# Turning the softmax maxima with a 32x32 block transposition, and a small Exp behind a square root

**Trace summary.** One profiled execution on the slowest core, in us unless ns is written; L12 is line 12 of the kernel. 1 busy time (PEld: TensorE's weight loads), 2 busy tenths in 40 slices (PEclk: granted clock), 3 DMA queues, 4 the chain that ended last, 5 costly groups with the idle time before them and its releaser, 6 DMA issues.

```text
span 2727.7 us, 43785 instructions
## 1 busy us (share of the span) xinstructions
PE 2631.3 (96%) x11136; PEld 1432.5 (53%) x11136; DVE 2051.3 (75%) x2056; ACT 1664.7 (61%) x2948; POOL 1865.0 (68%) x790
## 2 busy tenths in 40 slices
PE   7999999989999999999999999999999999999995
PEld 5888888754444444444444444444444444444441
DVE  6555555568888888888888888888888788888885
ACT  4333333245666666666666666666666666666664
POOL 1000000047888888888888888888888888888882
PEclk9999999989999999999999999999999999999998
DMA  7666666522333333333333333333333333333332
GB/s 256 221 230 228 226 227 231 179 78 75 92 95 94 94 94 97 100 98 102 94 100 96 94 94 94 94 99 100 97 97 96 97 96 96 97 95 94 94 95 71
DMA packets 215444, 327.80 MB, mean 120 GB/s; under 512 B 83248, under 2 KB 135600, under 8 KB 215408
## 3 DMA queue, kind: packets, MB, share of 16 engines
q1 hardware_dynamic: 215408, 327.36, 40.6%
HBM read 190.65 MB, written 101.97 MB: 107 GB/s over the span
## 4 chain that ended last, share of the span: by engine, by line
PE 73%; issue 3%; ACT 2%; DMA 1%; DVE 0%; POOL 0%; ACTq 0%; SPq 0%; POOLq 0%; DVEq 0%
PE pv L840 34%; PE qk_max L138 19%; PE score L828 17%; PE qk_max L854 2%; ACT probs L911 1%; PE qk_max L145 1%; ACT L911 0%; DMA recip<-recip_rows 0%; DMA recip_rows<-recip_m 0%; ACTq L910 0%; POOL sq L1113 0%; POOLq L650 0%; SPq L779 0%; POOL mean_ L1112 0%; DMA v_sb_<-v_rows 0%
## 5 line engine op out<-in xcount | busy, mean ns | idle before, releaser
L911 ACT ACTIVATE probs<-score 128x512 f32<-128x512 f32 x2048 | 1069.0, 601 | 533.8 <-PE score L828 523.4
L154 DVE TENSOR_REDUCE negmax<-qk_max 128x1 f32<-128x1024 f32 x1024 | 1195.2, 1213 | 257.9 <-PE qk_max L138 257.9
L840 PE MATMUL pv<-probs,vv_sb 128*64 128x512 f32 x4096 | 963.4, 602 | 0.0
L1095 POOL TENSOR_TENSOR last<-last,probs 128x1024 f32<-128x1024 f32 x378 | 900.4, 2382 | 45.1 <-ACT probs L911 19.0
L1091 POOL TENSOR_TENSOR last<-probs 128x1024 f32<-128x1024 f32 x126 | 299.1, 2374 | 747.7 <-ACT probs L911 747.7
L138 PE MATMUL qk_max<-k_sb,q_sb 97*128 97x512 f32 x2048 | 704.6, 425 | 9.9 <-PEq L206 6.8
L828 PE MATMUL score<-q_sb,k_sb 99*128 99x512 f32 x2048 | 674.0, 405 | 36.0 <-ACT probs L911 36.0
L840 PEld LDWEIGHTS pv<-probs,vv_sb 128*64 128x64 f32 x4096 | 259.7, 136 | 484.8 <-issue 413.2
L138 PEld LDWEIGHTS qk_max<-k_sb,q_sb 97*128 97x128 f32 x2048 | 340.9, 189 | 304.8 <-issue 214.5
L828 PEld LDWEIGHTS score<-q_sb,k_sb 99*128 99x128 f32 x2048 | 386.1, 189 | 213.7 <-ACT probs L911 136.9
L995 DVE TENSOR_REDUCE first<-probs 128x512 f32<-128x1536 f32 x256 | 486.7, 1902 | 0.3 <-ACT probs L911 0.3
(11 more groups left out here) (70 smaller groups left out, 1755.3 us busy)
## 6 DMA issues: line engine op xcount, KB each, us to landing
q_sb<-q_hi SPq DMA_DIRECT2D x256, 128.0 KB
k_sb<-k_hi SPq DMA_DIRECT2D x256, 128.0 KB
raw<-x SPq DMA_DIRECT2D x32, 512.0 KB, 7.0
raw<-kv SPq DMA_DIRECT2D x32, 512.0 KB, 3.3
q_hi<-out_hi SPq DMA_DIRECT2D x32, 512.0 KB, 2.7
q_lo<-out_lo SPq DMA_DIRECT2D x32, 512.0 KB, 4.0
k_hi<-out_hi SPq DMA_DIRECT2D x32, 512.0 KB, 2.7
k_lo<-out_lo SPq DMA_DIRECT2D x32, 512.0 KB, 3.6
```

The costliest lines, as they stand in the source:

```text
L154: dve.tensor_reduce(self.negmax[:, j % 2, n:n + 1], self.qk_max[:, (n + 1) % 2, :, :], AX_XY, ALU.max, negate=True).then_inc(self.max_take ...
L840: mm = pe.matmul(pv[64 * half:64 * half + 64, :], vv_sb[:, j, kt, :], probs[:, j % 2, kt, cols], start=(kt == 0), stop=(kt == KT - 1))
L911: act.activation(probs[:, j % 2, kt, cols], score[:, bank_of(i), :], ACT.Exp, scale=SCALE).then_inc(probs_ready, 1)
L1095: pool.tensor_tensor(last5[:, :], last5[:, :], probs[:, j % 2, kt, :], ALU.add).then_inc(last_added, 1)
```

**Old kernel.**

| what | value |
|---|---|
| median of 3 runs | 2730.78 us |
| profiled execution: time, span | 2729.55 us, 2727.7 us |
| mean granted TensorE clock | 0.993 |
| busy share: TensorE, VectorE, ScalarE, GpSimd | 96%, 75%, 61%, 68% |
| chain that ended last: TensorE | 73% |
| VectorE idle before the first maximum of a head, entering heads 1, 2, 3 and the next group's head 0 | 2.50, 0.61, 0.62, 1.20 us |
| ScalarE: loads of an activation table in `exp` (line 911), in `root` (line 945) | 31 of 1.283 us, 31 of 1.283 us |

**Reference program.**

```python
q = einsum('oc,bct->bot', Wq, x) + bq;  k, v likewise from ctx_2048
attn = softmax(einsum('bhqd,bhdk->bhqk', q * 32 ** -0.5, k), over k, masked)
mean = einsum('bhqk,bhkd->bhqd', attn, v)
ex2  = einsum('bhqk,bhkd->bhqd', attn, v * v)
std  = sqrt(relu(ex2 - mean * mean))
xn   = (x - mean_over_t) / sqrt(relu(var_over_t) + 1e-5), masked
out  = (xn * std + mean) * mask
```

**Patch.** The maxima of a head stay in one 128x32 tile. At the end of the last phase, VectorE makes the high part, the low part (two small reductions) and one 32x32 block transposition, for the head two ahead. TensorE's `turn`, the identity matrix, and the waits for them are gone, and so is the exception in the order of tile 4. The rows go to `q_sb` in four DMAs instead of two. Behind the square root ScalarE takes the Exp of one column into a tile that nobody reads.

```diff
     def load_maxrow(self, sp, g, j):
-        for n in range(2):
-            sp.dma_start(self.q_sb[self.MAX_ROW + n:self.MAX_ROW + n + 1, s, :]...,
-                         self.negmax_rows[:, n, :].bitcast(F32)).then_inc(self.maxrow_in[s], 16)
+        for b in range(P // self.HD):
+            to = self.q_sb[self.MAX_ROW:self.ROWS, s, :].bitcast(F32).rearrange("a (n b c) -> a n b c", ...)
+            sp.dma_start(to[:, :, b, :], self.turned[b * self.HD:b * self.HD + 2 * self.KT, :]
+                         ).then_inc(self.maxrow_in[s], 16)
-    def turn(self, pe, g, j, jobs):
-        pe.wait_ge(self.max_taken, jobs)
-        pe.transpose(self.qk_max[0:self.KT, self.TURN_PAIR, 0, 0:P], self.negmax[:, j % 2, :],
-                     self.ident[:, :]).then_inc(self.turned, 1)
     def take_rows(self, dve, g, j):
-        dve.wait_ge(self.turned, head + 1)
-        dve.tensor_copy(self.negmax_rows[:, 0, :], turned).then_inc(self.rows_hi, 1)
-        dve.wait_ge(self.rows_hi, head + 1)
-        dve.tensor_tensor(self.negmax_rows[:, 1, :], turned, self.negmax_rows[:, 0, :].bitcast(F32),
-                          ALU.subtract).then_inc(self.rows_done, 1)
+        dve.wait_ge(self.max_taken, self.JOBS * (head + 1))
+        dve.tensor_reduce(self.maxima[:, HI:HI + KT].bitcast(F32R), self.maxima[:, MAX:MAX + KT]...,
+                          AX_X, ALU.max, negate=True).then_inc(self.parts_done, 1)
+        dve.wait_ge(self.parts_done, 2 * head + 1)
+        dve.tensor_reduce(self.maxima[:, LO:LO + KT].bitcast(F32R), self.maxima[:, :]...[:, :, 0:3:2],
+                          AX_X, ALU.add, negate=True).then_inc(self.parts_done, 1)
+        dve.wait_ge(self.parts_done, 2 * head + 2)
...
+        dve.transpose(self.turned[:, :], self.maxima[:, :]).then_inc(self.rows_done, 1)
     # TensorE, attend
-                        if p == 1 and has_head(g, j + 1):
-                            mx.turn(pe, g, j + 1, ...)
                         for kt in TILES[p]:
-                            if kt == 4:
-                                scores(g, j, kt, 0)
                             if has_head(g, j + 2):
-                                if kt == 4:
-                                    pe.wait_ge(mx.rows_done, head + 2)
                                 mx.max_job(pe, g, j + 2, kt)
-                            if kt != 4:
-                                scores(g, j, kt, 0)
-                            scores(g, j, kt, 1)
+                            for half in range(2):
+                                scores(g, j, kt, half)
     # ScalarE, attend
                 act.activation(std, sq[:, :], ACT.Sqrt).then_inc(std_done, 1)
+                act.activation(table[:, :], ones[:, 0:1], ACT.Exp).then_inc(table_back, 1)
     # VectorE, attend
-                        if p == 1 and has_head(g, j + 1):
-                            mx.take_rows(dve, g, j + 1)
                         if has_head(g, j + 2):
                             for n in TILES[p]:
                                 mx.take_max(dve, g, j + 2, n)
+                            if p == PHASES - 1:
+                                mx.take_rows(dve, g, j + 2)
                         if p:
                             add_first(g, j, p - 1)
```

More of the change, by code:

```diff
@@ L59 @@
     JOBS = 8
-    SUM_PAIR, TURN_PAIR = 0, 1
+    SUM_PAIR = 0
+    HI, LO, MAX = 0, 8, 16
     def __init__(self, nc, ctx, T, scratch):
@@ L65, in __init__ @@
         self.scratch = scratch
+        self.nc = nc
         def sb(name, shape, dt):
@@ L78, in __init__ @@
         self.k_sb = sb("k_sb", [P, GH, T], F32R)
-        self.negmax = sb("negmax", [P, 2, self.KT], F32)
-        self.negmax_rows = sb("negmax_rows", [self.KT, 2, P], F32R)
+        self.maxima = sb("maxima", [P, self.HD], F32)
+        self.turned = sb("turned", [P, self.HD], F32)
         self.ones = sb("ones", [P, self.HD], F32)
-        self.ident = sb("ident", [P, P], F32)
         self.qk_max = psum("qk_max", [P, 2, 2, self.QH])
@@ L86, in __init__ @@
         self.ones_done = sem("ones_done")
-        self.ident_in = sem("ident_in")
         self.qk_in = [sem(f"qk_in{i}") for i in range(GH)]
@@ L91, in __init__ @@
         self.max_taken = sem("max_taken")
-        self.turned = sem("turned")
-        self.rows_hi = sem("rows_hi")
+        self.maxima_clear = sem("maxima_clear")
+        self.parts_done = sem("parts_done")
         self.rows_done = sem("rows_done")
@@ L104, in constants @@
         pool.memset(self.ones[:, :], 1.0).then_inc(self.ones_done, 1)
+        pool.memset(self.maxima[:, :], 0.0).then_inc(self.maxima_clear, 1)
     def load_qk(self, sp, g, j):
@@ L123, in load_maxrow @@
         sp.wait_ge(self.rows_done, 4 * g + j + 1)
-        for n in range(2):
-            sp.dma_start(self.q_sb[self.MAX_ROW + n:self.MAX_ROW + n + 1, s, :].bitcast(F32).rearrange(
-                             "a (t q) -> a t q", q=P),
-                         self.negmax_rows[:, n, :].bitcast(F32)
+        for b in range(P // self.HD):
+            to = self.q_sb[self.MAX_ROW:self.ROWS, s, :].bitcast(F32).rearrange("a (n b c) -> a n b c", b=P // self.HD,
+                                                                               c=self.HD)
+            sp.dma_start(to[:, :, b, :], self.turned[b * self.HD:b * self.HD + 2 * self.KT, :]
                          ).then_inc(self.maxrow_in[s], 16)
@@ L152, in take_max @@
         if n == 0:
-            wait(dve, self.turned, head - 1)
-        dve.tensor_reduce(self.negmax[:, j % 2, n:n + 1], self.qk_max[:, (n + 1) % 2, :, :], AX_XY, ALU.max,
-                          negate=True).then_inc(self.max_taken, 1)
+            wait(dve, self.rows_done, head)
+        dve.tensor_reduce(self.maxima[:, self.MAX + n:self.MAX + n + 1], self.qk_max[:, (n + 1) % 2, :, :], AX_XY,
+                          ALU.max).then_inc(self.max_taken, 1)
     def take_rows(self, dve, g, j):
-        head = 4 * g + j
-        turned = self.qk_max[0:self.KT, self.TURN_PAIR, 0, 0:P]
-        dve.wait_ge(self.turned, head + 1)
-        if j:
-            dve.wait_ge(self.maxrow_in[j - 1], 32 * (g + 1))
-        dve.tensor_copy(self.negmax_rows[:, 0, :], turned).then_inc(self.rows_hi, 1)
-        dve.wait_ge(self.rows_hi, head + 1)
-        dve.tensor_tensor(self.negmax_rows[:, 1, :], turned, self.negmax_rows[:, 0, :].bitcast(F32),
-                          ALU.subtract).then_inc(self.rows_done, 1)
+        head, KT = 4 * g + j, self.KT
+        dve.wait_ge(self.max_taken, self.JOBS * (head + 1))
+        dve.tensor_reduce(self.maxima[:, self.HI:self.HI + KT].bitcast(F32R),
+                          self.maxima[:, self.MAX:self.MAX + KT].rearrange("p (n o) -> p n o", o=1),
+                          AX_X, ALU.max, negate=True).then_inc(self.parts_done, 1)
+        dve.wait_ge(self.parts_done, 2 * head + 1)
+        with self.nc.allow_low_precision(reason="the low part of a float32r pair"):
+            dve.tensor_reduce(self.maxima[:, self.LO:self.LO + KT].bitcast(F32R),
+                              self.maxima[:, :].rearrange("p (t n) -> p n t", n=KT)[:, :, 0:3:2],
+                              AX_X, ALU.add, negate=True).then_inc(self.parts_done, 1)
+        dve.wait_ge(self.parts_done, 2 * head + 2)
+        if not (isinstance(head, int) and head == 0):
+            last = j - 1
+            dve.wait_ge(self.maxrow_in[last % self.GH], 64 * (g + last // self.GH + 1))
+        dve.transpose(self.turned[:, :], self.maxima[:, :]).then_inc(self.rows_done, 1)
 TILES_PER_GROUP = 64
@@ L185, in before_in_bank, with project @@
     return at
-def project(nc, x, kv, mask, wqT, bq, wkT, bk, wvT, bv, ident_in, scratch, norm_ab, mx):
+def project(nc, x, kv, mask, wqT, bq, wkT, bk, wvT, bv, scratch, norm_ab, mx):
     B, C, T = x.shape
@@ L200, in project @@
     TPB = 2 * TILES + TT
-    MAX0, TURN0, ROWS0, MAX1 = 2, 11, 11, 12
+    MAX0, ROWS0, MAX1, ROWS1 = 2, 11, 12, 21
     assert TPB % BANKS == 0 and CT == 4 and NH == 2
@@ L332, in _ @@
             load_w(2, wvT)
-            sp.dma_start(mx.ident[:, :], ident_in).then_inc(mx.ident_in, 16)
             def body(b, first=False, last=False):
@@ L525, in first_heads @@
             def first_heads(t):
+                if t == MAX0:
+                    dve.wait_ge(mx.maxima_clear, 1)
                 if MAX0 <= t < MAX0 + mx.KT:
@@ L530, in first_heads @@
                     mx.take_rows(dve, 0, 0)
+                if t == ROWS1:
+                    mx.take_rows(dve, 0, 1)
                 if MAX1 <= t < MAX1 + mx.KT:
@@ L597, in first_heads @@
                     mx.max_job(pe, 0, 0, t - MAX0)
-                if t == TURN0:
-                    pe.wait_ge(mx.ident_in, 16)
-                    mx.turn(pe, 0, 0, mx.JOBS)
                 if MAX1 <= t < MAX1 + mx.KT:
-                    if t == MAX1:
-                        pe.wait_ge(mx.rows_done, 1)
                     mx.max_job(pe, 0, 1, t - MAX1)
@@ L679, in attend @@
         ab = sb("ab", [P, 2], F32)
```

(14 more changed lines are left out.)

**Forecast.** TensorE, in order, was taken to wait in each phase for ScalarE's exponentials and, for the third maximum job, VectorE's first maximum. 2731 - 13 - 5 + 9 gave about 2722 us, between 2708 and 2740.

**Outcome.** Faster: a run takes 1.2% less time than it did.

The kernel after took 2699.16 us, the median of 4 runs (2697.62 to 2699.47), beside 2730.67 us for the kernel before: a ratio of 0.9883, 95% interval 0.9866 to 0.9900, so 31.5 us less. The forecast was 2722 us, between 2708 and 2740: the direction was right, the size was not.

The account below looks back on a forecast made before the run.

Parts of the forecast that it names:

- 13 less for the Exp: Behind the root on ScalarE: the Exp moves a table load into idle time, 0.45 us for each of some 30 groups.
- 5 less for the turn and the two VectorE instructions behind it: Start of phase 1: without VectorE's two small instructions, 0.04 us a head over 128 heads, 5 us less.
- 9 more for the new VectorE work at the end of a head: Two of four head boundaries in a group can't hide about 0.75 us; first maximum 0.14 us late, 64 times.
- The mechanism of the Exp: ScalarE behind the root: load and short Exp fill 1514.5 to 1516.0, copies follow, exponentials start near 1517.2 instead of 1517.74.
- the term of 0.45 us a group: Gain from the Exp behind the root in each of some 30 groups, 13 us less in all.
- a wait that the prediction had named: After the Exp, the sums leave PSUM later and hold up the next maximum job; gain taken as 0.45 us a group.
- The step behind it: At head boundaries TensorE already waits for the first maximum, so its 0.14 us of lateness counts 64 times, 9 us more.
- the strongest way to a slower kernel: VectorE's three instructions take 1.3 us, two boundaries a group lose 0.7 us, 45 us; near 2758 us. Slower by over 0.2%: 0.18.
- the turn itself frees little: TensorE, phase 1: the turn is shown as 0.27 us, but the next matmul starts 0.03 us behind it.
- the prediction's 0.04 us: Gain a head from removing VectorE's two small instructions at the start of phase 1; 128 heads, 5 us less.

**Why the direction was right and the size wrong.**

The kernel became 31.5 us faster (2730.67 to 2699.16 us); the forecast was 9 us, as the sum of 13 less for the Exp, 5 less for the turn and the two VectorE instructions behind it, and 9 more for the new VectorE work at the end of a head. The first term was too small, and the last one, which measured nothing, should not have been there. The main cause is the one-column Exp behind the square root: alone it made the kernel before 20 us faster (2731.46 to 2711.39 us), by cutting one phase in each group of four heads from 4.11 to 3.41 us. The moved maxima alone made 13 us (2718.11 us), 9 of them in the looped groups.

- **The mechanism of the Exp was right, its size was not.** The prediction said that the load of the exponential's table, 1.28 us, stood between the copying of the sums and exponentials whose scores were waiting, and that the Exp moves it into idle time. The timeline shows that. The step that failed is the term of 0.45 us a group, which measured 0.71 us. It took the small Exp and the two copies one behind the other by their lengths, 0.2 + 0.6 + 0.6 us, but on ScalarE they overlapped: the next instruction started 0.11 us behind the Exp and about 0.5 us behind each copy, and the two copies took 1.07 us together. So exponentials begin 0.90 us earlier in the phase, not 0.54. Of that, 0.71 us arrived: the sums leave PSUM later, and the second maximum job waits 0.55 us for them, a wait that the prediction had named. With the root and its loads left out the phase takes 3.18 us, like the others.
- **The cost of the new VectorE work was wrong.** The prediction charged 9 us, for three instructions that take 0.75 us against 0.61 us of idle time at two of four boundaries. They start 0.20 us apart, and the next instruction starts 0.13 us behind the last, 0.53 us from the first: the idle time holds them, with 0.15 us to spare, and the phases behind it stayed at 3.17 and 3.18 us. Again a sum of lengths stood for a sum of distances. The step behind it, that TensorE pays for a late maximum in full, was right: with 0.33 us more work there, 0.18 us more than fitted, the maximum came 0.18 us late, the phase grew by 0.17 us, and the kernel by 12 us. So the strongest way to a slower kernel was real, but the kernel stopped just short of it.
- **The gain in phase 1 came as forecast.** The prediction said that the turn itself frees little, and took 0.04 us a head with VectorE's two instructions behind it gone. It measured 0.04 us in heads 1 to 3. TensorE's turn, recorded with 0.27 us, is worth nothing: put back alone it left the phase at 3.18 us. Put back with VectorE's two reads of it, 0.28 us each, and the old order of tile 4, which alone changed nothing, the phase returned to 3.22 us and the kernel to 2705.61 us: the first maximum of the phase, for which TensorE waits, started 0.80 and not 0.77 us into it. No sum stands behind the prediction's 0.04 us, so that the size fits so well was luck.
- **One gain was not seen at all.** In the loop, the late one of two waits in front of VectorE's first maximum of a group stood on a register instruction and not on the reduction itself, and so it was with the first read of a turn: 0.09 us each time. The change happened to rearrange it: 0.18 us a group. Settling the old wait first in the kernel before took the same two phases from 3.26 and 3.31 to 3.18 and 3.22 us, and the kernel from 2731.46 to 2727.47 us.

In a group: 0.71 us from the Exp, 0.16 us from VectorE's two instructions (4 times 0.04) and 0.18 us from the register instructions make the 1.04 us measured, and 27 looped groups make 28.1 of the 31.9 us between the spans. The last 3.2 us, before the attention stage, are not shown to belong to the change: with the same first stage, other runs began that stage anywhere from 561.0 to 565.1 us.

That loads cost 1.28 us agrees with the Trainium skill, "ScalarE: Activation LUTs", section "What ACT_TABLE_LOAD costs". The same section adds about 1.38 us of draining to each switch, 2.66 us in all. Here the root starts 0.02 us behind its load (1495.52 + 1.28 and 1496.82 us), and the load of the kernel after's Exp starts 0.01 us behind the root (1496.82 + 1.06 and 1497.89 us), so by the measurement a switch in this place cost the load alone.

**What to carry to other kernels.**

Add up a chain by the distances between starts that the timeline shows for such instructions in a row, not by their lengths: lengths overlap, and where the new work stands against a known gap the difference decides between free and paid in full. When an engine switches between functions of two tables once in each round, place the switch back where the engine is idle, with an operation of one column; leave it out in the last rounds, where nobody needs the first table any more (here it added a load of 1.28 us in front of the last root). And look for the phase that differs from its sisters: 4.11 us beside 3.18, and 2.57 beside 2.08, were each one wait that a line could move, and removing what was left of both made 2674.42 us.

**What the runs showed of the hardware.**

- A 128x32 block transposition on VectorE takes 0.21 us, and several in a row start about 0.11 us apart.
- A VectorE copy of 8x128 from SBUF took 0.21 us alone and 1.79 to 2.28 us when it started during one of GpSimd's 128x1024 operations on two SBUF tiles; the same shape read from PSUM took 0.28 us in the mean, and the transposition, which reads SBUF, 0.21 us even beside GpSimd. Such a copy and a subtraction in each head, with the clock that fell behind them, made the kernel 370 us slower.
- A late wait that stands on a register instruction in front of VectorE's reduction, and not on the reduction itself, cost 0.09 us; on a semaphore instruction in front it was 0.06 us (702.310 and 702.374 us).
- A matmul of 8 columns of weights by 128 columns (the turn) is recorded with 0.27 us, but the next starts 0.03 us behind it.
